# Attention with low-rank projections and a mixture of experts: later work as one-bank jobs between score blocks

**Profile.** The page is one execution under the profiler, slowest core; times in us unless marked ns, Lnnn a source line. Parts: engine busy times, 40 slices in busy tenths (PEclk is TensorE's granted clock), DMA queues, the critical chain, the costliest instruction groups (busy, mean ns, idle before and its releaser), DMA issues.

```text
span 653.8 us, 10647 instructions
## 1 busy us (share of the span) xinstructions
PE 583.8 (89%) x4002; PEld 252.9 (39%) x4002; DVE 490.2 (75%) x1009; ACT 373.1 (57%) x520; POOL 130.4 (20%) x127
## 2 busy tenths in 40 slices
PE   2738765888889999999999999999999999999996
PEld 1425421344444334434344334434434443433332
DVE  6969669799967878788877877887787878788100
ACT  1536610111246666666666666676767666766896
POOL 6648524771000000000000000000000000057630
PEclk9868757999999999999999999999999999999999
DMA  4978769210000001210120012101200000011130
GB/s 126 157 159 205 226 210 233 73 54 8 13 8 16 14 15 37 67 36 18 45 71 24 15 45 66 33 18 58 65 14 15 13 17 18 11 37 49 51 110 21
DMA packets 49605, 40.40 MB, mean 62 GB/s; under 512 B 6963, under 2 KB 42291, under 8 KB 49555
## 3 DMA queue, kind: packets, MB, share of 16 engines
q1 hardware_dynamic: 47507, 35.50, 21.9%
q0 software_dynamic: 2048, 4.23, 2.3%
HBM read 23.35 MB, written 16.07 MB: 60 GB/s over the span
## 4 chain that ended last, share of the span: by engine, by line
PE 72%; DVE 16%; issue 4%; ACT 4%; DMA 1%; SPq 1%; POOL 1%; DVEq 0%; ACTq 0%
PE PS L965 20%; PE PS L808 18%; PE PS L950 15%; DVE MXP L647 6%; PE PS L920 5%; PE PS L915 4%; PE PS L883 3%; ACT U L543 2%; PE PS L925 2%; PE PS L935 1%; DVE U L728 1%; DVE U L727 1%; DVE U L635 1%; PE PS L849 1%; DVE U L593 1%
## 5 line engine op out<-in xcount | busy, mean ns | idle before, releaser
L647 DVE TENSOR_REDUCE MXP<-PS 128x1 f32<-128x512 f32 x512 | 336.6, 688 | 94.2 <-PE PS L808 93.7
L543 ACT ACTIVATE U<-PS 128x1024 f32<-128x1024 f32 x256 | 252.3, 1022 | 88.2 <-PE PS L950 82.3
L808 PE MATMUL PS<-KS,QS 96*128 96x512 bf16 x512 | 196.4, 392 | 23.7 <-DVE MXP L647 20.7
L965 PE MATMUL PS<-U 128*32 128x256 f32 x2048 | 159.4, 390 | 0.4 <-ACT U L543 0.4
L950 PE MATMUL PS<-QS,KS 99*128 99x512 bf16 x512 | 151.0, 379 | 1.5 <-ACT U L543 0.9
L808 PEld LDWEIGHTS PS<-KS,QS 96*128 96x128 bf16 x512 | 49.5, 97 | 140.6 <-DVE MXP L647 91.6
L441 POOL COPY U<-VALL 128x544 f32 (+1 forms) x8 | 5.3, 668 | 413.7 <-PE PS L965 413.7
L965 PEld LDWEIGHTS PS<-U 128*32 128x32 f32 x2048 | 42.3, 108 | 79.2 <-issue 73.4
L950 PEld LDWEIGHTS PS<-QS,KS 99*128 99x128 bf16 x512 | 47.6, 98 | 60.8 <-issue 15.0
L565 ACT ACTIVATE U<-PS 128x512 f32<-128x512 f32 x16 | 9.6, 597 | 60.1 <-PE PS L883 60.1
L524 ACT ACTIVATE U<-PS 128x256 f32<-128x256 f32 x41 | 15.7, 384 | 48.7 <-PE PS L925 48.7
(11 more groups left out here) (110 smaller groups left out, 502.9 us busy)
## 6 DMA issues: line engine op xcount, KB each, us to landing
split_scr<-U SPq DMA_DIRECT2D x16, 384.0 KB, 3.8
QS<-split_scr SPq DMA_DIRECT2D x12, 256.0 KB, 6.5
KS<-split_scr SPq DMA_DIRECT2D x12, 256.0 KB, 6.9
QS<-split_scr SPq DMA_DIRECT2D x24, 128.0 KB, 2.6
KS<-split_scr SPq DMA_DIRECT2D x24, 128.0 KB, 2.6
slot_x<-ZER SPq DMA_DIRECT2D x1, 2795.0 KB, 23.8
U<-slot_x SPq DMA_DIRECT2D x43, 65.0 KB, 1.8
slot_y<-U SPq DMA_DIRECT2D x41, 64.0 KB, 1.5
```

The costliest lines, as they stand in the source:

```text
L543: nc.scalar.activation(PR[:, (v % 2) * 2 + hp], PS[:, 2 * hp:2 * hp + 2, :], ACT.Exp, scale=SCALE).then_inc(p_done, 1)
L647: nc.vector.tensor_reduce(MXP[:, slot, row, j % 2:j % 2 + 1], PS[:, 4 + j % 2, :], AX.X, ALU.max).then_inc(a_max, 1)
L808: mm(PS[:, 4 + kh, :], QS[0:KR, par, head, qt * P:(qt + 1) * P], KS[0:KR, par, head, kh * CH:(kh + 1) * CH], start=True, stop=True).then_i ...
L965: last = mm(PS[j * VM:(j + 1) * VM, 6, q], VST[:, g, kt, j, :], PR[:, (u % 2) * 2 + j // 2, j % 2, q], start=(kt == 0 and part == 0), stop ...
```

**Starting point.**

- time, median of 3 runs (lowest to highest): 654.89 us (654.42 to 655.05)
- the profiled execution: its time, its span: 655.52 us, 653.8 us
- TensorE busy (PE), weight loads (PEld): 583.8 us, 252.9 us
- VectorE (DVE), ScalarE (ACT), GpSimd (POOL) busy: 490.2 us, 373.1 us, 130.4 us
- row maxima of the blocks, L647 on DVE: 512, 688 ns each, 336.6 us
- exponentials, L543 on ACT: 256, 1,022 ns each, 252.3 us
- values, L965 on PE (matmuls of 32 columns each): 2,048, 159.4 us busy
- shared expert's gate and up, L883 on PE, float32: 64 instructions (2 a matmul), 33.1 us busy
- projections of Q and K, L849 on PE, float32: 32 instructions (2 a matmul), 22.9 us busy

**Reference program.**

```python
xn = _layernorm(x, axis=-1)
x = x + _L0_attn_ref(xn, ...) + _L0_ffn_ref(xn, ...)
...
q = _lowrank(xh, Uq, Vq, bq); k = _lowrank(xh, Uk, Vk, bk); v = _lowrank(xh, Uv, Vv, bv)
attn = jax.nn.softmax(jnp.einsum('bqhd,bkhd->bhqk', q, k) / DH ** 0.5, axis=-1)
out = jnp.einsum('bhqk,bkhd->bqhd', attn, v)
...
normed = _layernorm(hidden_states, ln_w, ln_b); xf = normed.reshape(-1, h)
top_idx = jnp.argmax(xf @ router_w, axis=-1); top_score = sigmoid(max(logits))
hmid = silu(xe @ g) * (xe @ u); acc + hmid @ d            # for each expert, xe = xf * w
shared = silu(xf @ sh_gate) * (xf @ sh_up) @ sh_down
return hidden_states + routed + shared
```

**Change tried.** Only the first two chunks (the first sequence) are done ahead of the attention. A counter n runs over gaps, from -48 to 512; each gap below 464 has one block of the first pass, and from n = 0 on the gaps belong to the units. All else (x, q, k, v of chunks 2 to 7; z, the transposed second norm, of all; logits, ranks, gate, up and down of the shared expert, the tiles, maxima and outputs) is a job of bank 7 with a gap of its own; a job is written when the job before it has been read. Lead falls from 80 to 48 blocks. QS and KS hold three groups of four heads instead of two sequences of eight. Matmuls of 128 output partitions, but for the routed tiles, logits, ranks and transposes, are issued as four of 32 (mm4). The second norm's scale is computed from the first norm's variance; GpSimd does the norms of the later chunks, the residual sums, the splitting of the maxima and the adding of outputs. Tiles fall from 41 to 39. The diff, cut to its core:

```diff
-    NS = -(-(B * S + E * (P - 1)) // P)
+    NS = (B * S + E * (P - 1)) // P
...
+    NGRP, NBUF = B * G, 3
+    NHALF_G = 2 * NGRP
+    UPG = 2 * TB
+    NU = NGRP * UPG
+    NGAP = 4 * NU
+    BPH = HG * TC * 2
+    NBLK = NHALF_G * BPH
+    LEAD = 48
+    ZROWS = 7
+    taken, AT = {}, {}
+    def place(n, kind, k):
+        while n in taken:
+            n += 1
+        taken[n], AT[kind, k] = (kind, k), n
+        return n
+    for i in range(NHALF_G):
+        place(BPH * i - 12, "nm", i)
+    for j in range(NHALF_G - 1):
+        place(BPH * (j + 1) + 5, "out", j)
+    place(NGAP, "out", NHALF_G - 1)
+    for c in range(NCH):
+        place(3 * c - LEAD + 2, "z", c)
+    ROUTE = place(-22, "lg", 0) + 1
+    RANK = place(ROUTE + 8, "rank", 0) + 1
+    TILE0, TILE_STEP = 80, 9.0
+    for k in range(NS + 1):
+        n = place(TILE0 + int(k * TILE_STEP), "yx", k)
+        if k < NS:
+            n = place(n + 2, "gu", k)
+            place(n + 3, "ht", k)
+    for c, n in zip(range(2, NCH), (-8, 14, 112, 134, 240, 262)):
+        n = place(n, "x", c)
+        n = place(n + 3, "q", c)
+        n = place(n + 3, "k", c)
+        place(max(n + 3, (c // 2 - 1) * 4 * NU // B + 3 if c >= 4 else 0), "v", c)
+    for c in range(NCH):
+        n = 40 + 52 * c
+        for i in range(IC):
+            n = place(n, "gate", c * IC + i) + 4
+            n = place(n, "up", c * IC + i) + 4
+        place(n, "down", c)
+    IX = {taken[n]: i for i, n in enumerate(sorted(taken))}
...
+            def store_parts(c, k, done):
+                sp.dma_start(split_scr[k, :, :, c * CH:(c + 1) * CH].rearrange("a p n -> p a n"),
+                             PARTS[c if c < 2 else 0][:, k]).then_inc(done, 16)
+            for c in range(2):
+                for k in range(2):
+                    sp.wait_ge(low_done, 2 * c + k + 1)
+                    store_parts(c, k, pre_out)
+            sp.wait_ge(pre_out, 16 * 4)
+            for piece in range(N_GROUP):
+                load_piece(0, piece)
...
+                nc.vector.tensor_scalar(RSTD[:, c, 0, :], MV[:, c, :, 1], EPS, None, ALU.add)
+                nc.vector.tensor_scalar(RSTD[:, c, 1, :], MV[:, c, :, 1], 1.0 + EPS, EPS * EPS, ALU.mult,
+                                        ALU.add).then_inc(var_done, 1)
...
+            def residual(c):
+                t = slice(c * TC, (c + 1) * TC)
+                pool.wait_ge(xn_done, c + 1)
+                pool.wait_ge(z_done, c + 1)
+                o.done(nc.gpsimd.tensor_tensor(RES[:, t, :], RES[:, t, :], XN[:, c % 2], ALU.add))
+                nc.gpsimd.tensor_tensor(RES[:, t, :], RES[:, t, :], BVR[:, :].unsqueeze(1).to_broadcast([P, TC, D]),
+                                        ALU.add).then_inc(res_done, 1)
...
+                if kind == "gate":
+                    dve.wait_ge(gate_th, k + 1)
+                    nc.vector.scalar_tensor_tensor(HID[:, k % IC, :], TH[:, :], 1.0, PS[:, 7, :], ALU.add,
+                                                   ALU.mult).then_inc(misc_read, 1)
+                if kind == "up":
+                    dve.wait_ge(misc_ps, IX[kind, k] + 1)
+                    dve.wait_ge(misc_read, IX["gate", k] + 1)
+                    nc.vector.scalar_tensor_tensor(HID[:, k % IC, :], HID[:, k % IC, :], 0.5, PS[:, 7, :], ALU.mult,
+                                                   ALU.mult).then_inc(misc_read, 1)
+                if kind == "down":
+                    t = slice(k * TC, (k + 1) * TC)
+                    dve.wait_ge(res_done, k + 1)
+                    if outs_before(k):
+                        dve.wait_ge(o_done, outs_before(k))
+                    dve.wait_ge(misc_ps, IX[kind, k] + 1)
+                    nc.vector.tensor_tensor(RES[:, t, :], RES[:, t, :], PS[:, 7, :].rearrange("p (t d) -> p t d", t=TC),
+                                            ALU.add).then_inc(misc_read, 1)
...
+            def mm4(dst, lhsT, rhs, **flags):
+                for c in range(P // VM):
+                    cols = slice(c * VM, (c + 1) * VM)
+                    last = mm(dst[cols], lhsT[:, cols], rhs, **flags)
+                return last
...
-                mm(PS[:, 4 + kh, :], QS[0:KR, par, head, qt * P:(qt + 1) * P],
-                   KS[0:KR, par, head, kh * CH:(kh + 1) * CH], start=True, stop=True).then_inc(a_ps, 1)
...
+            def block_of_scores(m):
+                i, j = divmod(m, BPH)
+                g, qh = divmod(i, 2)
+                head, qt, kh = j // (2 * TC), qh * TC + j // 2 % TC, j % 2
+                if qh == 0 and j == 0:
+                    pe.wait_ge(group_in[g % NBUF], (g // NBUF + 1) * 16 * N_GROUP)
+                if m >= 2:
+                    pe.wait_ge(a_max, m - 1)
+                else:
+                    pe.wait_ge(rest_done, 2 + m + 1)
+                mm4(PS[:, 4 + kh, :], QS[0:KR, g % NBUF, head, qt * P:(qt + 1) * P],
+                    KS[0:KR, g % NBUF, head, kh * CH:(kh + 1) * CH], start=True, stop=True).then_inc(a_ps, 1)
...
+            def write_job(kind, k):
+                if kind is None:
+                    return
+                ix = IX[kind, k]
+                if ix == 0:
+                    pe.wait_ge(v_ev, 2)
+                else:
+                    pe.wait_ge(misc_read, ix)
+                if kind == "x":
+                    last = transpose_chunk(k, 7)
+                if kind in ("q", "k"):
+                    last = project(k, 0 if kind == "q" else 1, 7)
+                if kind == "v":
+                    last = project_values(k, 7)
...
+                if kind in ("gate", "up"):
+                    c, i = divmod(k, IC)
+                    if k == 0 and kind == "gate":
+                        pe.wait_ge(w2_in, 16 * N_W2)
+                    j = i + (IC if kind == "up" else 0)
...
-                    last = mm(PS[:, 2 * hp + j, :], KS[0:KM, b % 2, head, kt * P:(kt + 1) * P],
-                              QS[0:KM, b % 2, head, qh * CH:(qh + 1) * CH], start=True, stop=True)
+                    last = mm4(PS[:, 2 * hp + j, :], KS[0:KM, g % NBUF, 2 * hp + j, kt * P:(kt + 1) * P],
+                               QS[0:KM, g % NBUF, 2 * hp + j, qh * CH:(qh + 1) * CH], start=True, stop=True)
...
+            for n in range(-LEAD, NGAP + 1):
+                v, gap = divmod(n, 4)
+                if n == 0:
+                    pe.wait_ge(ones_in, 16)
+                    scores(0, 0)
+                    scores(0, 1)
+                if n + LEAD < NBLK:
+                    block_of_scores(n + LEAD)
+                if 0 <= n < NGAP:
+                    if gap < 2:
+                        scores(v + 1, gap)
+                    else:
+                        values(v, gap - 2)
+                write_job(*job(n))
...
```

More of the change, by code:

```diff
@@ L65, in build_kernel @@
[L65 to L75, removed]
@@ new lines, in build_kernel @@
+    for c in range(NCH):
[5 more added lines that the diff above has]
+    IX = {taken[n]: i for i, n in enumerate(sorted(taken))}
+    LOW_AT = {AT["k", c] + 8: c for c in range(2, NCH)}
+    PARTS_AT = {AT["k", c] + 14: c for c in range(2, NCH)}
+    XN_AT = {max(AT["x", c] - 8, -LEAD + 8 * c): c for c in range(2, NCH)}
+    PIECE_AT = {}
+    for g in range(2, NGRP):
+        first = max(AT["k", g // G * 2 + 1] + 18 + 24 * (g % G), 4 * UPG * (g - 2) + 2)
+        assert first + 24 <= 4 * UPG * g - LEAD, (g, first)
+        for piece in range(2 * NSLOT):
+            PIECE_AT[first + 2 * piece] = (g, piece)
@@ L199, in build_kernel @@
+        group_in = [sem(f"group_in{s}") for s in range(NBUF)]
+        gate_th, tile_th = sem("gate_th"), sem("tile_th")
+        mxl_done, tanh_done, oh_done, place_done, score_done, tile_expert = (sem(n) for n in (
+            "mxl_done", "tanh_done", "oh_done", "place_done", "score_done", "tile_expert"))
         zero_out, scat_out = sem("zero_out"), sem("scat_out")
@@ L201, in build_kernel, with job, outs_before, half_of @@
         ys_out = [sem(f"ys_out{s}") for s in range(2)]
-        tile_th, tile_h = sem("tile_th"), sem("tile_h")
         yg_in, routed_add = sem("yg_in"), sem("routed_add")
-        a_ps, a_max, nm_done, nm_in = (sem(n) for n in ("a_ps", "a_max", "nm_done", "nm_in"))
+        a_ps, a_max, max_done, nm_done, nm_in = (sem(n) for n in ("a_ps", "a_max", "max_done", "nm_done", "nm_in"))
         misc_ps, misc_read = sem("misc_ps"), sem("misc_read")
         s_ps, p_done, pv_done, o_ev, o_done = (sem(n) for n in ("s_ps", "p_done", "pv_done", "o_ev", "o_done"))
-        ones_in, vst_done, out_stored = sem("ones_in"), sem("vst_done"), sem("out_stored")
+        ones_in, out_stored = sem("ones_in"), sem("out_stored")
         block = ctx.enter_context(nc.Block())
[L210 to L227, removed]
+        N_W, N_W2, N_W3 = 12, 3, 2 + IC
+        N_GROUP = 2 * NSLOT
+        def job(n):
+            return taken.get(n, (None, None))
+        def outs_before(c):
```

(238 more changed lines are left out.)

957 lines of the change are left out of this document (354 added, 603 removed).

**Predicted.** It took a chain of small steps and stack reads to bound the prologue, TensorE the units, ScalarE those without blocks: 93 + 116 x 3.85 + 12 x 2.1 + 10 = 575 us; predicted 576, from 548 to 612.

**Effect.** The kernel now needs 12.5% more time.

The changed kernel takes 736.19 us (median of 4 runs, 734.97 to 738.42) against 654.97 us before: a ratio of 1.1245, 95% interval 1.1216 to 1.1274. It is 81 us slower. The profiled run has a span of 736.6 us.

The account below looks back on a forecast made before the run.

Parts of the forecast that it names:

- the price of the jobs: In the units: jobs cost 0.75 us a unit before, 0.85 with denser tiles, and moved work adds 0.5 on average.
- Only two chunks precede the blocks: Ahead of the units: two chunks take 45 us, 48 blocks about 1 us each; first unit at 93 us.
- A unit stays at 3.85 us: In 116 units with blocks: more job work and closer gaps balance, so each unit stays at 3.85 us, weighted over the stages.
- Twelve units without blocks and the end: After the last block: 12 units at 2.1 us, bound by ScalarE, and 10 us for the end.
- The four-way matmuls close the gaps around the values: In the units: most gaps around the values close, so a unit without jobs falls from 3.1 to 2.7 us.
- The strongest way to slower: In the units: issue-bound narrow matmuls, 0.33 us per four-way one, make a unit 5.4 us, total near 780; slower 0.04.
- VectorE stays "just under" TensorE: In the units: VectorE's work, 4 x 0.69 plus about 0.8 us a unit, stays just under 3.85 us.

**Why the prediction was wrong.**

The prediction said 576 us; it was 736 us, on the other side of the 655 us of before. The step that failed is the price of the jobs. A unit has four gaps; a gap is quiet when neither it nor the one before it holds a job. With 2.7 us for four quiet gaps, the forecast of 3.85 us leaves 1.15 us a unit for jobs: the TensorE time of the old and the moved ones, spread evenly, with VectorE's work taken as running beside it. Four quiet gaps took 4 x 0.68 = 2.7 us, as forecast; the jobs took 2.3 us, twice what was counted, and a unit 5.0.

The main cause of the slowdown is the spacing of the jobs. All jobs share one PSUM bank, TensorE writes a job only when the job before it has been read, and it does its work in order, so that a job put in the gap right behind another holds up everything that follows: the next block, and with it VectorE. Of 224 jobs, 83 stood so. With the same jobs set at least one free gap apart, the kernel took 666.4 us, 1.0196 of the kernel before instead of 1.1245: 68 us of the 81. About 12 of these belong to a queue on GpSimd, by a run with that queue thinned out; some 56 are left, and the changed kernel's own intervals give 54 for the neighbours.

That does not yet give the forecast: without neighbours a unit still takes 4 x 1.11 = 4.44 us. Most of that, as far as the trace shows, is what the forecast counted as running side by side. In the trace without neighbours a gate or up product of the shared expert, 0.88 us on TensorE and 0.68 us of reading on VectorE, lengthens the gaps by 1.46 us; a q or k product, 0.86 us on TensorE and read by ScalarE alone, by 0.96. Both engines are filled in a quiet gap, so that a job adds the time of both. This is read from the trace and was not tested by a run of its own.

The Trainium skill, "TensorE: Matmul & The Clock Gate", section "The mechanism", says that matmuls start and end in strict program order. The trace agrees: the next blocks waited behind an up product that stood 1.21 us for its bank, though their own banks were free.

Step by step:

- Only two chunks precede the blocks, so that the first unit starts at 93 us. Right in kind, too small by 18 us: the first block came at 48 us (forecast 45), the first unit at 111, against 187 before. The 48 blocks of the lead, put at about 1 us each, took 63 us instead of 48, and one job, the logits with its 64 matmuls, held VectorE up for 13.6 of them. The granted clock was 0.50 meanwhile, the lower of the two levels; what it cost there was not separated. That is 76 us of gain, where the forecast had 92.
- A unit stays at 3.85 us. This is the step that failed: 5.0 us, which makes 116 x 1.15 = 133 us. About 53 of them are the neighbours, 12 GpSimd's queue, and the rest, 116 x 0.59 = 68 us, is still there without both. I added up the TensorE time of the moved jobs and spread it evenly; I did not look at which gaps they fall into, nor at who has to read the bank before the next may be written. A gap with a job behind another took 2.35 us on the mean, one with a job behind a free gap 1.46, a quiet one 0.68.
- Twelve units without blocks and the end take 35 us: they took 47. Why stays open.
- The four-way matmuls close the gaps around the values, 3.1 us to 2.7 a unit. True where it could be seen: 0.89 us became 0.66, with 0.44 for the values where the forecast had 0.43. But with wide matmuls the kernel took 739.1 us, only some 5 us more in place of the 46 that I counted: gaps without a job were 19 us longer in all, but the gaps with a job 13 us shorter. The Trainium skill, "TensorEngine Tiling (Array Packing)", section "Key Properties", says that a change of the tiling mode drains TensorE. The trace agrees in sign: from a wide block to the values' start 0.31 us, from a four-way one 0.22.
- The strongest way to slower is the issue of narrow matmuls, near 780 us. The side was right and the reason wrong: the run with wide matmuls shows no cost of issue.
- VectorE stays "just under" TensorE. As a sum of busy time that holds: it is 59% busy and idles 235 us for blocks. But its readings lie on the path that TensorE waits for, and were counted as if they did not.
- Not in the forecast at all: GpSimd splits the maxima behind its own queue of row scatters and gathers. With those thinned out the kernel was 12 us faster.

What the move was worth shows in the shared expert: left out, the changed kernel lost 84 us and the kernel before 10 us. Ahead of the units it ran beside the scatter, which took as long. As jobs without neighbours it still cost 33 us by a run without it, in which new waits came up, and 60 us by the gaps of its jobs. The first unit came 76 us sooner, and that was paid back in the units: even without neighbours the kernel is 2% slower than before. How these 13 us divide between the shared expert, the later chunks and the splits of the maxima (16 jobs in place of 8) was not separated.

**What to carry to other kernels.**

When work is cut into jobs that hand over one buffer on an engine that works in order, cost each job by the time until its buffer has been read, not by its own length, and place the next one after that; where the reader has no time to spare either, add its time to the job's price; a placing rule that takes "the next free slot" undoes even spacing without a word. Before moving work out of a prologue, leave it out there and time it: what that saves is about what moving this piece can gain, here 10 us for the shared expert; look in the trace at what then bounds the stretch, here the scatter and a lower clock. A duty that the main chain waits for does not belong behind a long queue on its engine.

**What the runs showed of the hardware.**

- Four matmuls of 32 output partitions in place of one of 128 take the same pitch: the next matmul starts 0.22 us later in both forms, and the whole kernel, with 7,919 in place of 3,983 matmul records, is some 5 us faster than with wide ones (734 us in place of 739).
- An indirect row DMA holds GpSimd for 0.96 us, and one starts each 1.26 us; 32 of them took 40 us in the kernel before, and other work of that engine waits for them unless it is placed between them (in the changed kernel a transpose of the maxima waited up to 11.1 us).
- With TensorE 18.1 of 20 us busy (60 to 80 us of the changed kernel) the granted clock still was 0.50; from 300 to 400 us it was 1.00 with 85.5 of 100 us busy.
- In the kernel without neighbours and without the shared expert a quiet gap took 1.28 us at a granted clock of 0.50 (173 to 175 us) and 0.65 us, the median, at 1.00. The clock had fallen to 0.50 soon after a wait of TensorE of 10.4 us began, and stayed there until 176 us.
